# z split between ScalarE and VectorE, TensorE's groups in the order P, V, conv3, h1 interleaved for keys and values, TensorE's loop over six samples

**Profiler page.** How to read it: one execution, slowest core, us unless ns; L and a number is a source line. 1 busy time by engine, 2 the same in 40 slices (tenths; PEclk the granted TensorE clock), 3 DMA queues, 4 the chain that set the end, 5 groups by cost and what they waited for, 6 DMA issues and landing times.

```text
span 5393.4 us, 160959 instructions
## 1 busy us (share of the span) xinstructions
PE 4693.7 (87%) x61228; PEld 3322.4 (62%) x61228; DVE 2963.1 (55%) x6855; ACT 3079.9 (57%) x5672; POOL 1372.4 (25%) x1097
## 2 busy tenths in 40 slices
PE   3898888888988888888888888888898888888888
PEld 2566665666656666656666566666566665666665
DVE  6555555555555555555555555555555555555554
ACT  1665555655556655556555566555565555655555
POOL 0222233222232222322222322223222233222233
PEclk8999999999999999999999999999999999999999
DMA  2554555554656545555455555455564555555544
GB/s 101 178 172 147 167 183 166 173 155 151 186 158 185 162 144 175 174 176 178 144 160 178 165 177 168 146 174 176 165 186 142 165 178 165 173 164 153 175 153 126
DMA packets 446009, 884.89 MB, mean 164 GB/s; under 512 B 34210, under 2 KB 117282, under 8 KB 445236
## 3 DMA queue, kind: packets, MB, share of 16 engines
q1 hardware_dynamic: 445236, 874.15, 53.1%
HBM read 537.84 MB, written 336.18 MB: 162 GB/s over the span
## 4 chain that ended last, share of the span: by engine, by line
PE 73%; DVE 11%; issue 8%; ACT 7%; DVEq 0%; DMA 0%; SPq 0%; ACTq 0%; POOL 0%; POOLq 0%
PE CO L449 18%; PE CO L437 14%; PE VO L521 12%; PE PB L485 11%; PE VO L460 8%; ACT h L740 4%; DVE st L977 3%; PE VO L467 3%; DVE t L987 3%; PE VO L418 2%; PE PB L437 2%; ACT pw L686 1%; PE SM L530 1%; DVE w1s L958 1%; ACT xr L652 1%
## 5 line engine op out<-in xcount | busy, mean ns | idle before, releaser
L1174 POOL TENSOR_TENSOR xr<-xr,t 128x512 f32 (+1 forms) x1024 | 1301.1, 1271 | 3809.7 <-DVE t L989 3807.6
L686 ACT ACTIVATE pw<-PB 128x496 f32<-128x496 f32 (+1 forms) x2944 | 1520.7, 589 | 1018.0 <-PE PB L485 1012.7
L987 DVE SCALAR_TENSOR_TENSOR t<-xr,coef,CO 128x512 f32<-128x512 f32 x896 | 669.0, 747 | 1062.2 <-PE CO L437 1033.5
L437 PE MATMUL CO<-h,w3t 128*128 128x512 f32 x1792 | 1007.9, 645 | 248.5 <-ACT h L740 246.3
L521 PEld LDWEIGHTS VO<-pw,win 128*32 128x32 f32 x32768 | 674.8, 113 | 720.0 <-issue 711.6
L449 PE MATMUL CO<-xr,w1s 128*128 (+1 forms) x4096 | 1001.0, 400 | 123.4 <-DVE t L987 121.2
L485 PE MATMUL PB<-q,e 128*128 128x128 bf16 x12288 | 910.9, 226 | 97.7 <-issue 52.8
L449 PEld LDWEIGHTS CO<-xr,w1s 128*128 128x128 f32 x4096 | 801.9, 200 | 304.5 <-issue 191.5
L485 PEld LDWEIGHTS PB<-q,e 128*128 128x128 bf16 x12288 | 736.3, 102 | 266.3 <-issue 153.9
L521 PE MATMUL VO<-pw,win 128*32 128x96 f32 (+1 forms) x32768 | 875.6, 250 | 0.5
L740 ACT ACTIVATE h<-VO,bsh,bsc 64x256 f32<-64x256 f32 x1024 | 572.9, 559 | 372.5 <-PE VO L521 362.3
(11 more groups left out here) (164 smaller groups left out, 2379.0 us busy)
## 6 DMA issues: line engine op xcount, KB each, us to landing
xr<-in_x SPq DMA_DIRECT2D x256, 1024.0 KB, 7.9
out<-xr SPq DMA_DIRECT2D x256, 1024.0 KB, 5.8
win<-vpad SPq DMA_DIRECT2D x256, 512.0 KB, 5.0
q<-qparts_d SPq DMA_DIRECT2D x512, 192.0 KB, 4.8
qparts_d<-qp SPq DMA_DIRECT2D x256, 192.0 KB, 2.8
q<-qparts_d SPq DMA_DIRECT2D x256, 128.0 KB, 5.0
vpad<-vt SPq DMA_DIRECT2D x512, 32.0 KB
pw<-in_w SPq DMA_DIRECT2D x2, 256.0 KB
```

Source lines behind the costliest of these rows:

```text
L437: mm(o[:, :], w3t[:, oc * P:(oc + 1) * P], z[:, u % 2, :], start=True, stop=True).then_inc(s_c3, 1)
L686: nc.scalar.activation(dst, src, ACT.Copy).then_inc(s_pa, 1)
L987: link(v.scalar_tensor_tensor(tt, xs(b, u, oc), coef[:, 0, oc:oc + 1], o[:, :], ALU.mult, ALU.add), s_co, n + 3)
L1174: v.tensor_tensor(o, o, t[:, oc % 2, :], ALU.add).then_inc(s_fin, 1)
```

**Starting point.**

| | before |
|---|---|
| time, median of 3 runs (lowest to highest) | 5397.8 us (5385.79 to 5401.77) |
| profiled execution: time, span | 5395.21 us, 5393.4 us |
| TensorE busy, mean granted clock | 4693.7 us (87%), 0.948 |
| TensorE weight loads | 3322.4 us (62%) |
| VectorE, ScalarE, GpSimd busy | 2963.1, 3079.9, 1372.4 us (55%, 57%, 25%) |
| chain that ended last | PE 73%, DVE 11%, issue 8%, ACT 7% |

**Reference program.**

```python
x = x + L0(_gn(x))      # per-sample channel gate from a 9-qubit state simulation
x = x + L1(_gn(x))      # lambda layer, below
# L1, with width 128, 4 heads of 32 values, 16 keys, 15 x 15 positions:
h = relu(bn(conv1x1(x, conv1_w)))
q = bn(conv1x1(h, q_w)); k = softmax(conv1x1(h, k_w), axis=1); v = bn(conv1x1(h, v_w))
pos = position_lambdas(emb, v)                        # 15x15 convolution of v
content_lambda = einsum('bkm,bvm->bkv', k, v)
out = einsum('bhkn,bkv->bhvn', q, content_lambda) + einsum('bhkn,bkvn->bhvn', q, pos)
z = relu(bn(out))
return relu(bn(conv1x1(z, conv3_w)) + residual)
```

**Patch.** Six things are changed together. ScalarE makes only the lower half of z (two operations instead of four); VectorE makes the upper half with two scale-and-shift operations from PSUM and one max in SBUF, and signals it by `s_zd`. In each group of `sample` the V pieces come ahead of `conv3`. `conv1` writes its pixels in another order, so that the stationary operand of `keys_values` is 128 columns side by side instead of every fourth; the two readers of the queries in PSUM (ScalarE and VectorE) put them back in the old order through their access patterns. VectorE takes the statistics of unit 4, 5 and 6 of the next sample in pairs between its `final`s. SyncE issues a load ahead of a store at three units. TensorE's loop holds six samples a turn instead of two (5 turns instead of 15); the other engines' loops stay.

```diff
--- before.py
+++ after.py
@@ -131,6 +131,10 @@
         SM = pb("SM")
         VO = [pb(f"VO{i}") for i in range(2)]
         CO = [pb(f"CO{i}") for i in range(2)]
+
+
+        q_order = VO[0][:, :].rearrange("p (n o b) -> p o b n", n=4, o=NO)
+        by_block = lambda ap: ap.rearrange("p (o b n) -> p o b n", o=NO, n=4)
 
         s_in = sem("s_in")
         s_zero = sem("s_zero")
@@ -174,6 +178,8 @@
         s_cd = sem("s_cd")
         s_vo = sem("s_vo")
         s_z = sem("s_z")
+        s_zd = sem("s_zd")
+        s_zl = sem("s_zl")
         s_c3 = sem("s_c3")
         s_co = sem("s_co")
         s_t = sem("s_t")
@@ -357,10 +363,10 @@
                             q8_load(6, q_landed(b, 3), (s_cd, b * NU + 5))
                         else:
                             q8_load(s + 2, (s_cd, b * NU + s + 1))
+                    if 3 <= s < 6 and ahead:
+                        load_next(b + 1, s + 2)
                     if s >= 2:
                         store(b, s - 2)
-                    if 3 <= s < 6 and ahead:
-                        load_next(b + 1, s + 2)
                     if s >= 6 and ahead == 2:
                         load_next(b + 2, s - 6)
                     if s < 5:
@@ -433,6 +439,7 @@
 
                 n = 4 * (b * NU + u) + oc
                 pe.wait_ge(s_z, b * NU + u + 3)
+                pe.wait_ge(s_zd, b * NU + u + 1)
                 pe.wait_ge(s_co, n + 1)
                 mm(o[:, :], w3t[:, oc * P:(oc + 1) * P], z[:, u % 2, :], start=True, stop=True).then_inc(s_c3, 1)
 
@@ -440,7 +447,7 @@
                 i = k % 2
                 if k >= 2:
                     pe.wait_ge(s_h1, b * NU + k - 1)
-                o = CO[i][:, :].rearrange("p (y x k m) -> p y k m x", y=2, x=8, k=4)
+                o = CO[i][:, :].rearrange("p (n y x b) -> p y b n x", n=4, y=2, x=8)
                 for c in range(CC):
                     if k == 0:
                         pe.wait_ge(s_gd, GD * b + 7 + c)
@@ -456,8 +463,10 @@
                     pe.wait_ge(s_kvev, b * NU + k)
                 else:
                     pe.wait_ge(s_z, b * NU + 2)
+                    if not (isinstance(b, int) and b == 0):
+                        pe.wait_ge(s_zd, b * NU)
                 for n in range(4):
-                    last = mm(VO[1][:, n * 48:(n + 1) * 48], h1[:, k % 2, n:UN:4], wkvt[:, :],
+                    last = mm(VO[1][:, n * 48:(n + 1) * 48], h1[:, k % 2, n * P:(n + 1) * P], wkvt[:, :],
                               start=True, stop=True)
                 last.then_inc(s_kv, 1)
 
@@ -581,10 +590,10 @@
                     if s < NU - 1:
                         for f in range(3 * q, 3 * q + 3):
                             p_bank(b, s + 1, f)
+                    for k in (2 * q, 2 * q + 1):
+                        v_piece(b, s, k, first)
                     if s:
                         conv3(b, s - 1, q, CO[q % 2])
-                    for k in (2 * q, 2 * q + 1):
-                        v_piece(b, s, k, first)
 
                 step = lambda n: None if last else gstep(b + 1, n)
                 for f in range(3):
@@ -602,6 +611,7 @@
                 for s in range(1, NU):
                     if s >= 2:
                         pe.wait_ge(s_z, b * NU + s + 1)
+                        pe.wait_ge(s_zd, b * NU + s - 1)
                     if s == 7:
                         step(5)
                     content(b, s, True)
@@ -618,8 +628,8 @@
             for k in range(1, 7):
                 gstep(0, k)
             phase_a(0, False)
-            with pe.Fori(0, (NB - 2) // 2) as i:
-                for b in (2 * i, 2 * i + 1):
+            with pe.Fori(0, (NB - 2) // 6) as i:
+                for b in (6 * i + d for d in range(6)):
                     sample(b, False)
                     phase_a(b + 1, True)
             sample(NB - 2, False)
@@ -664,7 +674,7 @@
                 act.wait_ge(s_q, pi + 1)
                 if not (isinstance(pi, int) and pi == 0):
                     act.wait_ge(s_qw, 32 * pi)
-                nc.scalar.activation(qp[:, 0, :], VO[0][:, :], ACT.Identity, bias=bsh[:, 1:2]).then_inc(s_qa, 1)
+                nc.scalar.activation(by_block(qp[:, 0, :]), q_order, ACT.Identity, bias=bsh[:, 1:2]).then_inc(s_qa, 1)
 
             def query_mid(b, a):
                 pi = b * PAIRS + a
@@ -736,10 +746,8 @@
                 act.wait_ge(s_vo, b * NU + u + 3)
                 for hl in range(2):
                     rows = slice(64 * hl, 64 * hl + 64)
-                    for yh in range(2):
-                        ins = nc.scalar.activation(z[rows, u % 2, 256 * yh:256 * yh + 256],
-                                                   VO[u % 2][64 * yh:64 * yh + 64, 256 * hl:256 * hl + 256], ACT.Relu,
-                                                   bias=bsh[rows, 2:3], scale=bsc[rows, 2:3])
+                    ins = nc.scalar.activation(z[rows, u % 2, 0:256], VO[u % 2][0:64, 256 * hl:256 * hl + 256], ACT.Relu,
+                                               bias=bsh[rows, 2:3], scale=bsc[rows, 2:3])
                 ins.then_inc(s_z, 1)
 
             def gate(b):
@@ -978,6 +986,15 @@
                 if oc == CC - 1:
                     ins.then_inc(s_bs, 1)
 
+            def z_half(b, u):
+                dve.wait_ge(s_vo, b * NU + u + 3)
+                for hl in range(2):
+                    rows = slice(64 * hl, 64 * hl + 64)
+                    ins = v.tensor_scalar(z[rows, u % 2, 256:512], VO[u % 2][64:128, 256 * hl:256 * hl + 256],
+                                          bsc[rows, 2:3], bsh[rows, 2:3], ALU.mult, ALU.add)
+                link(ins, s_zl, b * NU + u + 1)
+                v.tensor_scalar(z[:, u % 2, 256:512], z[:, u % 2, 256:512], 0.0, None, ALU.max).then_inc(s_zd, 1)
+
             def final(b, u, oc, o):
 
                 n = 4 * (b * NU + u) + oc
@@ -1002,11 +1019,11 @@
 
             def queries(b, a):
                 pi = b * PAIRS + a
-                tt = t[:, a % 2, :]
+                tt = by_block(t[:, a % 2, :])
                 dve.wait_ge(s_qa, 2 * pi + 1)
                 if a < 2:
                     dve.wait_ge(s_fin, 4 * NU * b + 4)
-                v.scalar_tensor_tensor(tt, VO[0][:, :], bsh[:, 1:2], qp[:, 0, :], ALU.add, ALU.subtract
+                v.scalar_tensor_tensor(tt, q_order, bsh[:, 1:2], by_block(qp[:, 0, :]), ALU.add, ALU.subtract
                                        ).then_inc(s_qd, 1)
 
             def query_lo(b, a):
@@ -1096,15 +1113,21 @@
                 content(b)
                 if not last:
                     stats(b + 1, 3)
+                z_half(b, 0)
                 for s in range(1, NU - 2):
+                    ahead = {1: 4, 4: 5, 5: 6}.get(s, 0) if not last else 0
                     for k in range(4):
+                        if k == 3:
+                            z_half(b, s)
                         final(b, s - 1, k, CO[k % 2])
-                    if not last and s not in (2, 3):
-                        stats(b + 1, {1: 4, 4: 5, 5: 6}[s])
+                        if ahead and k < 2:
+                            stats(b + 1, ahead, (2 * k, 2 * k + 1))
                 f = lambda u, k: final(b, u, k, CO[k % 2])
                 if last:
                     for u in (5, 6):
                         for k in range(4):
+                            if k == 3:
+                                z_half(b, u + 1)
                             f(u, k)
                     return
                 (first_units, shift, deviation, pooled, state, measured, excited, pooled_again, weights, bias
@@ -1120,6 +1143,7 @@
                 state()
                 f(5, 2)
                 measured()
+                z_half(b, 6)
                 f(5, 3)
                 excited()
                 f(6, 0)
@@ -1128,6 +1152,7 @@
                 weights()
                 f(6, 2)
                 f(6, 3)
+                z_half(b, 7)
                 bias()
 
             for u in range(NU):
```

**Forecast.** The prediction took TensorE to bound the units and first stage, and VectorE's chain the gate. Gains of 185 (z), 165 (keys and values) and 38 us (loop), 388 us together, gave 5010 us, range 4900 to 5160.

**After the run.** Faster: a run takes 8.2% less time than it did.

The changed kernel takes 4955.66 us (median of 4 runs, 4947.67 to 4963.84) against 5397.39 us before (5385.79 to 5401.77): a ratio of 0.9185, with a 95% interval of 0.9162 to 0.9207, or 442 us less. The profiled execution took 4947.67 us.

The account below looks back on a forecast made before the run.

Parts of the forecast that it names:

- That TensorE bounds the units and the first stage, and VectorE the gate: TensorE busy 39.01 of 43 us in units, 51.76 of 52 in first stage; at the gate VectorE's chain sets the pace.
- that risk: In the units, transfers' share already 0.84; a shorter unit presses on it, keeping the range open upwards.
- z, forecast at 185 us net: First conv3 of a unit: wait vanishes at six units a sample, about 1.1 us each; net 5.8 us a sample.
- the pay-back at the gate: At the gate, two halves of z join VectorE's linked chain, costing about 1 us a sample.
- That both halves of the z change are needed: In the units, splitting z with VectorE and putting V ahead of conv3 were counted together for one 185 us gain.
- Keys and values, forecast at 190 us, 165 us of it at the end: First stage: strided weight loads are the cost; 2,048 records fall from 0.234 to 0.14 us each.
- The loop, forecast at 38 us: TensorE's loop returns: 14 issue waits, 52.8 us in all, 3.8 us each; 4 remain.
- The way to a slower kernel: Gate and first-stage end lengthen 4 us a sample, strided loads prove no slower, transfers absorb unit gains: 5460 us; slower 0.03.

**Why the sum came out near while its terms were off.**

The main cause of the 442 us is two removals of work or waiting from TensorE where it sets the pace. The larger is the order of h1, which lets TensorE load keys-and-values weights from columns side by side: with that part alone undone in the changed kernel it took 270 us more. The other is the wait of the first conv3 of each unit for z, 246 us in the kernel before and gone after; with z back on ScalarE and conv3 back ahead of V, the rest of the change kept, the kernel took 162 us more. 270 + 162 = 432 of the 442 us. The rest, about 10 us, holds the longer loop of TensorE, the statistics in pairs and the loads ahead of stores; the last two were not tried alone, so what each of them gives or costs stays open.

The forecast of 5010 us lay 54 us above the measured time, and that is luck in part: its term for keys and values was 105 us too low, its terms for z and for the loop were 23 and 38 us too high.

**That TensorE bounds the units and the first stage, and VectorE the gate: right.** TensorE was busy for 39.01 of 43 us and 51.76 of 52 us there, and at the gate for 28.00 of 37 us. Afterwards it is busy for 42.20 of 42.20 us in four units of a sample, and the period of a unit there fell from 11.66 to 10.54 us, 1.12 us each, where about 1.1 us had been forecast. The transfers' share rose there from 0.84 to 0.90, and TensorE waited for none in these units: that risk did not come true.

**z, forecast at 185 us net: right in kind, 23 us too high.** The wait did vanish; the pay-back at the gate was larger than the 1 us a sample that was allowed for. With z whole and in the old order, the first conv1 waited 120 us and the gate's products 41 us; in the changed kernel these are 166 and 81 us. That is 46 + 41 = 87 us for 32 samples, 2.7 us a sample, of which 17 us come back at the next product of the gate; another 16 us went into a longer busy time of TensorE. So 248 - 87 + 17 - 16 = 162 us. With the new order of TensorE's groups and z whole on ScalarE the two waits were 152 and 68 us: 59 of the 87 us come with the order, though it gives VectorE no work, and 27 us with the split. The likely reason for the 59 us is that VectorE was busy for 27 of 36 us around the gate before and for 27 of 33 us after, so that faster units reach the same linked chain earlier and wait; this was not tried by itself.

**That both halves of the z change are needed: not so.** The prediction counted the split and the order as one cause. With the order alone (all of z on ScalarE) the kernel took 182 us less than with neither, with the split alone 50 us less, with both 162 us less. The order is enough, because TensorE then has the last conv3 (1.05 us), content (0.55), P (0.78) and V (0.74), 3.1 us, between the end of VO and z's first reader, and ScalarE's four operations need 4 x 0.56 = 2.2 us. On top of it the split only puts two operations of 0.55 us and one of 0.38 us on VectorE, also at units 6 and 7, where VectorE's chain sets the pace; without it the kernel took 19 us less, little more than the spread of the runs, and TensorE's two waits at the gate were 27 us shorter.

**Keys and values, forecast at 190 us, 165 us of it at the end: the mechanism right, the size too small.** This is the step that missed most. The strided load is the cause: each record took 0.234 us with every fourth column and 0.125 us with columns side by side, where 0.14 us had been forecast; the group fell from 480.2 to 255.2 us, by 225 us. Two more things were left out. The products right behind the group were longer with the strided loads too, by 42 us, and most of that was the clock: with the old order put back, the granted clock fell to its lower level (1.2 GHz) for 3.4 us behind the last strided loads in 21 of 32 samples, and the stretch of keys and values then took 46.36 us and not 44.79, 33 us in all; before the fall TensorE was busy for 4.60 of 4.80 us, with its weight loads taking 4.43 us of them. In the changed kernel the clock stays at full speed in this stretch in all 32 samples, and it takes 37.98 us. And nothing was lost on the way to the end: with the old order in the changed kernel the waits at the gate and for the content copy were 166 and 90 us, as without it. So 225 + 42 = 267 us of busy time stand against 270 us of time, while the forecast let only 165 of its 190 us reach the end; ScalarE was busy for only about 30 of 50 us in the first stage, and left room. The Trainium skill, SBUF — State Buffer, Door 1, speaks of 16-byte lines and of a penalty for each access that crosses to a new line; a step of four float32 is 16 bytes, one line for each element, and the 0.11 us that each record lost agree with such a penalty. The same passage counts a stride of 4 fp32 as free, and there the measurement says otherwise: at a step of exactly four, a record took 0.234 and not 0.125 us.

**The loop, forecast at 38 us: wrong.** The issue wait was read as time on the path because it stood in front of TensorE. With that edit alone in the kernel before, the time was 5398 us against 5390 us; the issue wait fell from 52.8 to 16.1 us, and TensorE's wait for VectorE's copy of the content sums rose from 45.0 to 91.5 us. VectorE's own loop of two samples returns at the same place and costs it 35 us in 14 waits ahead of that copy, and TensorE needs the copy after only twelve more matmul records. The two returns ran side by side, and at 13 of 14 of them the chain that ended last went through VectorE's (2.80 us in one); shortening TensorE's laid the other bare. Undoing the edit in the changed kernel shows the same exchange, 50.8 us of issue and 50.9 us of wait, at 4941 us. The Trainium skill, Runtime: NRT & Kernel Launch, Instruction fetch mechanics, says that a taken branch out of the current two pages forces a fetch before execution goes on; the traces agree, with up to 4.4 us a return on TensorE and up to 2.8 us on VectorE, and with 538 packets in the instruction queue of the kernel before against 513 with the longer loop alone.

**The way to a slower kernel did not come true.** The strided reads of the queries cost nothing: ScalarE's took 87.8 us and VectorE's 96.1 us in both orders. The gate stretch did not grow but shrank, from 35.8 to 33.3 us. The 5460 us given for this way does not follow from its own terms: 4 us in each of 32 samples are 128 us, which less the loop's 38 us gives about 5490 us. So the three terms of the forecast, 185 + 165 + 38 = 388 us, met 162 + 270 + about 0 = 432 us.

**What to carry to other kernels.**

When a small matmul's group is as long as its weight loads, compare it in the same trace with a group of equal weights that lie side by side: the difference times the count is the gain in that group (0.234 against 0.118 us here). Look at the granted clock behind it too, since a group that mostly waits for its loads can be followed by a fall of the clock, which other products pay for (33 us here). Before an engine's wait is counted as a gain, look at what that engine needs next and when it would be ready without the wait; where two engines return from a loop at one place, shortening one return wins nothing. And where two edits aim at one wait, try each alone: the one that moves independent work into the gap may make the other, which puts work on another engine, a cost.

**What the runs showed of the hardware.**

A stationary operand of 128 x 128 float32 with a step of four elements took 499.5 us of load time for 2,048 records, and 266.2 us with its columns side by side: 0.244 against 0.130 us each. The two rows of weight loads, with the old order of h1 put back and in the changed kernel (line, engine, groups, busy us and mean ns):

```profile
...
L469 PEld LDWEIGHTS VO<-wkvt,h 128*128 128x128 f32 x2048 | 499.5, 326 | 27.0 <-issue 18.3
...
```

```profile
...
L469 PEld LDWEIGHTS VO<-wkvt,h 128*128 128x128 f32 x2048 | 266.2, 191 | 41.9 <-issue 31.9
...
```

The granted clock fell to its lower level behind such strided loads in 21 of 32 samples, and behind loads of columns side by side in none; the query products right behind them took 674 ns on average, with up to 1116 ns, in the kernel with the strided loads, and 618 ns, with up to 643 ns, in the other. On the PSUM side no such cost was seen: conv1 took 404 ns a record when it wrote with a step of 32 elements and 402 ns with a step of 8 (a write side by side was not tried), and ScalarE and VectorE read PSUM with a step of 128 elements as fast as side by side. A return of TensorE's loop took up to 4.4 us, about two fifths of a unit.
